# Eight weight loads issued by the last stage itself, the router loaded at code tile 170, the output scale rows placed over the attention input

## The edit

`load` takes a number of loads to leave over; stage g leaves eight, and the load call of stage f, which stands unchanged behind three small loads, issues them. Stage m issues at most 14 code loads, at most one in three tiles (before: one in two tiles, the rest of the 24 after its last tile); the other ten stand at the start of stage g. `SNO` lies over the f16 input `XH` (and `XL` behind it), free once the last of the QKV tiles has been used, and its split is placed around the last head group. The buffer `early` is no longer needed for it, so the router is loaded at code tile 170 (ENDED[7] + 12), into a tensor `router` of [128, 16, 80] at the same address: 5120 bytes in one piece per partition, where it was 16 pieces of 320 bytes.

```diff
+F_LEFT = 8
+CODES_IN_M = 14
-    def load(self, eng, name):
+    def load(self, eng, name, left=0):
...
-        until = min(end + RING, len(self.freed))
+        until = min(end + RING, len(self.freed)) - left
...
-                if 2 * codes + 5 <= n - 6:
+                if codes < CODES_IN_M and 3 * codes + 5 <= n - 6:
                     st.load_codes(pool, codes)
                     codes += 1
...
-            for j in range(codes, RING):
-                st.load_codes(pool, j)
...
-        SNO = ar.over("SN0", "SNO", [P, O_CHAINS, NT])
-        SNOR = ar.over("SN0", "SNOR", [P, O_CHAINS, NT], F32R)
+        SNO = low.over("XH", "SNO", [P, O_CHAINS, NT])
+        SNOR = low.over("XH", "SNOR", [P, O_CHAINS, NT], F32R)
...
-        LOAD_O_ROWS = ENDED[7] + 12
+        LOAD_O_ROWS, ROUTER = ENDED[N_QKV - 1] + 3, ENDED[7] + 12
...
-        SPLIT_O = [step(i, 14) for i in range(3, NKV)] + [step(NKV - 1, 20)]
+        SPLIT_O = [step(NKV - 1, at) for at in (-4, 0, 4, 14, 18, 22)]
-        ROUTER = ZERO_O + 10
...
-            st.load(sp, "g")
+            st.load(sp, "g", F_LEFT)
...
+            for j in range(CODES_IN_M, RING):
+                st.load_codes(pool, j)
...
             def load_o_rows():
+                act.wait_ge(st.codes_used, last_tile(N_QKV - 1) + 1)
+                act.dma_start(SNO[:, :, :], t["g_scale_rows_o"]).then_inc(o_rows_loaded, 16)
+
+            def load_router():
                 act.wait_ge(zero_done, ropes_until(2 * ROWS_EARLY // 4 - 1))
-                act.dma_start(SNO[:, :, :], t["g_scale_rows_o"]).then_inc(o_rows_loaded, 16)
-
-            def load_router():
-                act.wait_ge(zero_o_done, O_CHAINS)
-                act.dma_start(env["early"][:, :, 0:AR], t["f_router"]).then_inc(env["router_loaded"], 16)
+                act.dma_start(env["router"][:, :, :], t["f_router"]).then_inc(env["router_loaded"], 16)
...
-        A = ar.shared("A", env["early"], EARLY_BYTES)[:, :, 0:AR]
+        A = ar.shared("A", env["router"], EARLY_BYTES)
...
+        router = nc.alloc_sbuf_tensor_at("router", [P, KD, AR], F32, offset=arena.next)
```

More of the change, by code:

```diff
@@ L1640, in load_o_rows @@
             def load_o_rows():
-                act.wait_ge(zero_done, ropes_until(2 * ROWS_EARLY // 4 - 1))
+                act.wait_ge(st.codes_used, last_tile(N_QKV - 1) + 1)
                 act.dma_start(SNO[:, :, :], t["g_scale_rows_o"]).then_inc(o_rows_loaded, 16)
             def load_router():
-                act.wait_ge(zero_o_done, O_CHAINS)
-                act.dma_start(env["early"][:, :, 0:AR], t["f_router"]).then_inc(env["router_loaded"], 16)
+                act.wait_ge(zero_done, ropes_until(2 * ROWS_EARLY // 4 - 1))
+                act.dma_start(env["router"][:, :, :], t["f_router"]).then_inc(env["router_loaded"], 16)
             def copy_raw(c):
@@ L2100, in perceiver_layer @@
         early = nc.alloc_sbuf_tensor_at("early", [P, KD, P], F32, offset=arena.next)
-        env = {"early": early, "row_stats": row_stats, "router_loaded": nc.alloc_semaphore(name="router_loaded"),
+        router = nc.alloc_sbuf_tensor_at("router", [P, KD, AR], F32, offset=arena.next)
+        env = {"early": early, "router": router, "row_stats": row_stats, "router_loaded": nc.alloc_semaphore(name="router_loaded"),
                "m_read_loaded": nc.alloc_semaphore(name="m_read_loaded"), "R": R, "H": H, "ident": ident, "weights": weights, "out_stored": nc.alloc_semaphore(name="out_stored"),
```

## The program it belongs to

```python
x = x + xattn(layernorm(x))        # stages a (attention) and m (MLP)
x = x + gqa(layernorm(x))          # stage g: 4-bit integer weights
x = x + ffn(layernorm(x))          # stage f: routed FFN

def _dequant_matmul(x, qw, scales):            # q, k, v and o of stage g, GS = 128
    w = (qw.astype(jnp.float32) - ZERO) * jnp.repeat(scales, GS, axis=0)
    return x @ w

# stage f
base_out = jnp.einsum('bsi,oi->bso', x, base_w) + base_b
res_hidden = jnp.einsum('bsi,ri->bsr', x, A)
logits = jnp.einsum('bsi,ei->bse', x, router_w)
# softmax, top 2 of 16 experts, their weights in combine
delta = jnp.einsum('bse,bsr,eor->bso', combine, res_hidden, B)
return base_out + delta * SCALING
```

## Baseline

| | |
|---|---|
| median of 3 runs | 469.62 us (467.05 to 472.86) |
| the profiled execution | 466.48 us |
| its span, slowest core | 464.7 us (the eight: 456.7 to 464.7) |
| PE, DVE, ACT, POOL busy | 375.9, 335.0, 265.7, 193.9 us |
| DMA queue q0 (codes) | 20.97 MB |
| DMA queue q1 (SyncE's loads) | 37.08 MB |
| DMA queue q10 (ScalarE's loads) | 3378 packets, 2.14 MB |

### One profiled run, no edit

One profiled execution on the slowest core, in us unless ns is written; L12 is line 12 of the kernel. 1 busy time (PEld: TensorE's weight loads), 2 busy tenths in 40 slices (PEclk: granted clock), 3 DMA queues, 4 the chain that ended last, 5 costly groups with the idle time before them and its releaser, 6 DMA issues.

```text
span 464.7 us, 9758 instructions; the slowest of 8 cores (456.7 to 464.7 us)
## 1 busy us (share of the span) xinstructions
PE 375.9 (81%) x3832; PEld 327.3 (70%) x3832; DVE 335.0 (72%) x509; ACT 265.7 (57%) x793; POOL 193.9 (42%) x199
## 2 busy tenths in 40 slices
PE   3939798568779947998989989989988994349996
PEld 2918787566558747897979888879978883337565
DVE  2787717576986689989889777667787775353895
ACT  1526633445467403866786887877877771253471
POOL 0453002176767422296395555546533100400552
PEclk9867889788888989999999999999999998576999
DMA  7999960223999999999999999999999879990001
GB/s 194 329 340 307 347 239 1 76 92 23 77 84 85 85 87 156 117 87 87 86 89 86 87 89 92 144 83 85 89 87 87 78 242 305 337 305 0 2 0 45
DMA packets 20577, 60.80 MB, mean 131 GB/s; under 512 B 5538, under 2 KB 6050, under 8 KB 20020
## 3 DMA queue, kind: packets, MB, share of 16 engines
q0 software_dynamic: 5760, 20.97, 53.6%
q1 hardware_dynamic: 11394, 37.08, 24.3%
q10 hardware_dynamic: 3378, 2.14, 1.9%
HBM read 122.57 MB, written 0.52 MB: 265 GB/s over the span
## 4 chain that ended last, share of the span: by engine, by line
PE 31%; DVE 14%; ACT 8%; DMA 7%; issue 2%; POOL 2%; DVEq 0%; ACTq 0%; POOLq 0%
PE g_bank L1725 10%; PE g_bank L1726 9%; DMA early<-in_f_router 7%; DVE g_bank L1502 5%; ACT g_bank L1633 4%; ACT g_E L1667 2%; PE g_bank L1780 2%; DVE WL L299 1%; PE f_bank L319 1%; PE g_bank L1798 1%; DVE g_low_INV L1484 1%; PE f_bank L321 1%; PE f_bank L320 1%; PE g_bank L1744 1%; PE g_bank L1791 1%
## 5 line engine op out<-in xcount | busy, mean ns | idle before, releaser
L1633 ACT ACTIVATE g_bank<-g_bank,tables_ST 128x128 f32<-128x128 f32 x292 | 80.4, 361 | 31.5 <-PE g_bank L1726 31.0
L299 POOL TENSOR_TENSOR WL<-ring,WH 128x512 fp32r<-128x512 f32 x49 | 66.7, 1373 | 75.7 <-ACT WH L290 75.5
L1725 PE MATMUL g_bank<-g_low_XH,ring 128*128 128x128 f16 x768 | 91.9, 219 | 7.1 <-DVE g_bank L1502 2.8
L1726 PE MATMUL g_bank<-g_low_XL,ring 128*128 128x128 f16 x768 | 91.7, 219 | 0.0
L1502 DVE TENSOR_TENSOR g_bank<-g_bank,tables_ST 128x512 f32<-128x512 f32 x117 | 76.4, 692 | 18.3 <-PE g_bank L1726 17.4
L290 ACT ACTIVATE WH<-ring 128x512 fp32r<-128x512 f32 x105 | 62.6, 627 | 42.0 <-PEq L173 14.8
L1725 PEld LDWEIGHTS g_bank<-g_low_XH,ring 128*128 128x128 fp8e4 x768 | 74.4, 98 | 11.8 <-DVE g_bank L1502 4.8
L299 DVE TENSOR_TENSOR WL<-ring,WH 128x512 fp32r<-128x512 f32 x56 | 59.7, 1098 | 23.9 <-ACT WH L290 23.7
L1726 PEld LDWEIGHTS g_bank<-g_low_XL,ring 128*128 128x128 fp8e4 x768 | 75.1, 98 | 1.1 <-issue 1.0
L1725 PE MATMUL g_bank<-g_CH,ring 128*128 128x128 f16 x512 | 62.9, 219 | 6.1 <-ACT g_bank L1633 4.6
L1502 DVE TENSOR_TENSOR g_bank<-g_bank,tables_STO 128x512 f32<-128x512 f32 x79 | 52.9, 694 | 19.4 <-PE g_bank L1726 18.9
(11 more groups left out here) (348 smaller groups left out, 790.7 us busy)
## 6 DMA issues: line engine op xcount, KB each, us to landing
ring<-in_g_stream POOLq DMA_DIRECT2D x40, 512.0 KB, 88.3
ring<-in_m_stream SPq DMA_DIRECT2D x26, 512.0 KB, 19.3
ring<-in_f_stream SPq DMA_DIRECT2D x24, 512.0 KB, 18.5
ring<-in_a_stream SPq DMA_DIRECT2D x8, 512.0 KB, 15.8
residual<-in_x SPq DMA_DIRECT2D x4, 256.0 KB, 6.9
early<-in_a_read SPq DMA_DIRECT2D x1, 1024.0 KB, 10.7
early<-in_m_read SPq DMA_DIRECT2D x1, 1024.0 KB, 4.9
early<-in_g_scale_rows SPq DMA_DIRECT2D x1, 1024.0 KB, 14.3
```

Of the source, the lines that this page charges most:

```text
L299: eng.tensor_tensor(self.WL[n % PART_SLOTS][:, :], self.tile(name, t), f32(self.WH[n % PART_SLOTS][:, :]), ALU.subtract).then_inc(self.lo_ ...
L1633: last = act.activation(dst[:, j, :], src[:, j, :], ACT.Copy, scale=ratio(c, k)[:, j:j + 1])
L1725: pe.matmul(bank[:, cols], codes[:, cols], high[:, k, :], start=k == 0 and j == 0, stop=False, skip_group_check=True)
L1726: mm = pe.matmul(bank[:, cols], codes[:, cols], low_part[:, k, :], start=False, stop=True, skip_group_check=True)
```

## A guess before measuring

The prediction took the kernel between stages g and f to be bound by the issuing of loads, not an engine. It summed 8.7 + 5.1 + 1.5 - 1, about 14 us gained, to 455.5 us, range 449 to 463.

## On the chip

New time over old: 0.9516, so faster.

The kernel after took 447.35 us (median of 4 runs, 447.04 to 448.62), the kernel before 470.77 us beside it (467.05 to 472.86): a ratio of 0.9516 (95% interval 0.9449 to 0.9583), 23.4 us faster. The profiled execution took 447.25 us, with a span of 445.5 us. The same pair was measured again in a later set of runs: ratio 0.9691 (0.9657 to 0.9725), 451.0 us against 464.2 to 465.6 us. (Four runs of the kernel before in that set, at 473.5 to 474.9 us, and one of the kernel after at 456.5 us, were disturbed and stand in no ratio.) So the change is worth 3.1 to 4.8%, depending on the set of runs.

What follows compares the result with a forecast made beforehand.

Steps and rivals of the forecast that it cites:

- The barrier: Between stages g and f: with 16 loads ahead instead of 24, stage f opens at 392.2 us, 8.7 us gained.
- The router: In stage f: loaded at code tile 170, it lands long before use, giving back ScalarE's 5.1 us wait.
- The clock: Around the idle barrier and after the router wait: shorter gaps leave less slow clock, 1 to 2 us gained.
- Stage g: Router's 640 KB may cost the codes 1 to 2 us, mostly under slack; GpSimd's moved steps fall into idle time.
- The codes: Code loads in stage g: issuing ten later should not empty their queue; router traffic may cost 1 to 2 us.

## Afterwards

### Why the prediction was too cautious

**What caused the gain.** The start of the router products in stage f had two lines of work ahead of it, and the change shortened both. One was SyncE's 24 weight loads, whose issue held the barrier until 397.1 us by the mean of the cores, while VectorE had finished at 388.4. The other was the router load, which ScalarE issued at 378.2 us and which landed at 410.6. With eight loads left to stage f alone, the barrier gap fell from 9.85 to 1.1 us and the time stayed (465.8 against 466.3 us), since the router still landed at 411.3. With the router in one piece and early alone the time fell by 5.9 us to 460.3, and the barrier kept the rest. With both, and the codes as before, it fell by 18.4 us on the same chip; the whole change brought 14 and 23 us in two sets of runs. A third, smaller cause hangs on these: with shorter waits TensorE's clock is back at its upper level when the router products start.

**The barrier, forecast at 8.7 us: right in size, partly by luck.** Measured 8.15 us (means of the cores), 7.7 on the slowest core. The forecast took SyncE's 16 loads at the mean pace of all 24 from the same start, and so had it done at 390.5 us; it was done at 389.96. Two errors cancel in this: 16 loads took 13.0 us and not 18.4, as the last ones of 24 are the slow ones (in the kernel before, too, the first 16 took 13.2 us), and SyncE started 4.8 us later, as the last codes landed later. On five of the eight cores VectorE, and not SyncE, then decided when stage f opened. The forecast also counted the barrier as a gain that stood by itself, and it does not: the run with this part alone showed it to be worth nothing until the router no longer lands last.

**The router, forecast at 5.1 us: right in size, but the early place it was put down to was not needed.** Measured 4.66 us. The router did land long before it was used, 14 us after its issue at 282 us. The run with the load back in its old place but in one piece took 450.4 us beside 451.0 of the kernel after, so the number of pieces was enough: 9.8 us to land instead of 32.5. A rate that fits: in 391 to 401 us the 16 DMA engines moved 317 GB/s, so an engine took about 0.21 us for a 4096-byte packet of a weight load. If an engine takes a router piece and a weight packet in turn, its 128 pieces of 320 bytes last at least 128 x 0.21 = 26 us. That is an estimate, argued and not shown. By the Trainium skill, "DMA: Bandwidth & Descriptors", section "Queues, rings and completion order", each DMA engine round-robins between its queues, and drains a whole packet of several descriptors from one before it switches. The traces agree that the queues share an engine: issued into the stream of weight loads, the load in one piece landed after 9.8 us and did not wait for the stream to end. How many pieces go at a turn no run here shows. The same page gives 512 bytes as the least size for full rate ("Specifications"); the old pieces had 320, and their packets took the engines under 3 us more than the large ones, so this is a small part of the 32.5 us.

**The clock, forecast at 1 to 2 us: half its size.** This is one of the two terms of the forecast that failed. The 52 matmuls from the first router product to the read of its sum took 12.19 us before and 9.16 us after, 3.03 us; on the slowest core the granted clock went from 0.65 to 1.00 there. Before, TensorE had sat idle for 6.3 us ahead of them and its clock had fallen to half, 1.2 of 2.4 GHz. In the kernel before with 20 idle-time products in that wait the stretch fell to 9.74 us and the time by 1.4 us, which shows the cost apart from the wait. By the Trainium skill, "TensorE: Matmul & The Clock Gate", section "Part 1: The HAM clock gate (the "warmup" mystery)", half rate is the default state of the array's clock, and activity lifts it; the trace of the slowest core agrees, with the clock at 0.50 from 413 us, in the idle wait, to 424 us, in the work behind it, and at 1.00 from 426 us.

**Stage g, forecast as a loss of about 1 us: wrong sign.** This is the second term that failed. The forecast had only the codes in it, and put GpSimd's moved split steps at nothing, as falling into its idle time. Stage g took 1.5 us less in the first measurement. In the kernel before, a VectorE instruction that takes 0.17 us by its median took 2.16 us beside a split step, and TensorE waited 1.5 us behind it on each core; with the steps moved that wait is gone. Stage g fell from 218.8 us to 217.3, and it was as short with the codes issued as before (217.4 us) and with only the router and the scale rows changed (217.6 us). It also began 0.65 us earlier in the first profile; the other profiles, of kernels with and without the change, began between 170.0 and 171.5 us, later than both, so this is spread and not an effect.

**The codes themselves slipped more than forecast.** The last ones, forecast to slip by 1 to 2 us, slipped by 3.9 us against the start of stage g, and in the second measurement of the same kernel by 7.3 us. There TensorE waited up to 2.9 us for them, which is where the slack of the forecast ended. They slipped by 3.6 us with the router early and the codes issued as before, and by 4.0 us with the router late and the codes issued later. The load of the scale rows was moved in all of these kernels, so how much of the slip each part gives stays open.

**The rest is the spread of the times.** The gain of 23.4 us is 18.0 us in the stages by the means of the cores, 1.2 us of a smaller spread between cores, and 4.3 us by which the runs of before stood above the profiled one. Against the 18.0 us the forecast sum of 8.7 + 5.1 + 1.5 - 1 = 14.3 us fell 3.7 short: 1.5 of it the clock, 3.2 stage g and its start (1.5 + 0.65 + 1), less 1.0 by which the barrier and the router gave less than forecast. The forecast of 455.5 us stood 8.1 us above the measured 447.35. Of this, 3.7 us are those terms, 1.2 the spread between cores, and 3.1 come from its base: it started from a median of 469.62 us, while the execution whose rows gave the terms took 466.48. In the second measurement the time was 451.0 us and the gain 14 us, just as forecast, but that is partly luck: against the first profile of the kernel before, the clock was again worth 3.0 us there, the barrier 7.4, and stage g nothing, as TensorE waited for codes.

### What to carry to other kernels

Where two waits end one behind the other, price each with the other taken away: shortening the first alone can bring nothing. Look at the pieces of a small load before moving it: beside a stream of large packets, 2048 pieces of 320 bytes took 32.5 us and the same bytes in 128 pieces took 9.8. Price the first loads of a queue apart from the last ones: 16 of 24 took less than half of the issue time. Count the clock after an idle gap as a term, from a stretch of the same matmuls at both levels.

### What the runs showed of the hardware

- SyncE's issue of a 512 KB load took 0.33 to 0.92 us for the first 13 and 1.7 to 2.2 us for the last ones of the 24, while the DMA engines moved about 317 GB/s. The first 16 took 13.2 us to issue and all 24 took 27.65, so the last eight cost more than half of the time.
- A load of 2048 small pieces took 32.5 us when another queue issued all its 24 large loads in one row beside it, and 31.8 us when the last eight of them came after a pause of about 9 us. The same bytes in 128 pieces took 9.8 us (8.1 to 11.4 on the eight cores).
- A VectorE instruction on four columns, 0.17 us by its median, took 2.16 us beside a GpSimd instruction of 2.35 us and ended with it, on the slowest core at 339.15 and 339.13 us. It was so on all eight cores (2.15 to 2.16 us).
- One kernel had its last codes 203.9 us after the start of stage g in one profile and 207.3 us in another, and its time moved from 447.4 to 451.0 us.
